# Layer 2 of a two-layer graph kernel: 69 of 79 fp32 tiles as three fp32r products each

### What is the reference?

```python
def layer1(x, item, adj, W_item, b_item, W_user, b_user):
    h = item @ W_item.T + b_item                     # 10000 x 128
    b = x @ W_user.T + b_user
    return relu(adj @ h + b)                         # adj is 10000 x 10000

def layer2(x, adj, W, a):
    Wh = x @ W
    e = leaky_relu(Wh @ a[:128] + (Wh @ a[128:]).T, 0.2)
    att = softmax(where(adj > 0, e, -9e15), axis=1)
    return elu(att @ Wh)

x = layernorm(x + layer1(x, item_feat, adj, W_item, b_item, W_user, b_user))
x = layernorm(x + layer2(x, adj, W, a))
```

### Which lines change?

For the 69 tiles that stand between the chunks of layer 1, ScalarE copies the weights (`prob_hi`) and, once for two tiles, the scaled rows (`right_hi`) into fp32r; VectorE subtracts to get the low parts (`prob_lo`, `right_lo`); and TensorE makes three fp32r products in place of one fp32 product, for each of the three column ranges. The copies and subtractions stand two chunks after the weights, the products three chunks after them (before: in the same chunk). `prob_hi` and `prob_lo` have one buffer each. The last ten tiles keep their fp32 products. The scratch for dynamic transfers is set to 1024.

```diff
@@ -112,6 +112,8 @@
 
 
 SLOTS, L2_REST = layer2_slots()
+HI_AFTER = 2
+ATTEND_AFTER = 3
 
 PAIRS = -(-STEPS // 2)
 RIGHT_SLOTS = {(OWN_BLOCKS, 17): 0, (OWN_BLOCKS, 19): 1, **{(OWN_BLOCKS + 1, 2 * j - 3): j for j in range(2, 2 * OWN_BLOCKS)},
@@ -140,6 +142,10 @@
         adj_hi = sb("adj_hi", [P, SPLIT, SUB * IB], F32R)
         adj_lo = sb("adj_lo", [P, SPLIT, SUB * IB], F32R)
         prob = sb("prob", [P, PROBS, OWN_PAD])
+        prob_hi = sb("prob_hi", [P, OWN_ROWS], F32R)
+        prob_lo = sb("prob_lo", [P, OWN_ROWS], F32R)
+        right_hi = sb("right_hi", [P, 4, D], F32R)
+        right_lo = sb("right_lo", [P, 4, D], F32R)
         h_sum = prob[:, :, :].rearrange("p b w -> p (b w)")[:, 0:H_SUMS * CH * D].rearrange("p (b w) -> p b w", b=H_SUMS)
         s_diag = prob[:, 1, 0:OWN_W]
         area_f = sb("area_f", [P, OWN_PAD])
@@ -242,6 +248,10 @@
         right_made = sem("right_made")
         mask_unpacked = sem("mask_unpacked")
         weights_made = sem("weights_made")
+        right_hi_made = sem("right_hi_made")
+        right_lo_made = sem("right_lo_made")
+        weights_hi_made = sem("weights_hi_made")
+        weights_lo_made = sem("weights_lo_made")
         step_contracted = sem("step_contracted")
         columns_summed = sem("columns_summed")
         x1_sum_product = sem("x1_sum_product")
@@ -492,6 +502,18 @@
                 if b < STEPS - 1:
                     mm.then_inc(step_contracted, 1)
 
+            def attend_split(b):
+                pe.wait_ge(right_lo_made, b // 2 + 1)
+                pe.wait_ge(weights_hi_made, b + 1)
+                for n, (lo, w) in enumerate(L2_COLS):
+                    nc.tensor.matmul(acc2[n][:, 0:w], right_hi[:, b % 4, :], prob_hi[:, lo:lo + w], start=b == 0, stop=False)
+                for n, (lo, w) in enumerate(L2_COLS):
+                    nc.tensor.matmul(acc2[n][:, 0:w], right_lo[:, b % 4, :], prob_hi[:, lo:lo + w], start=False, stop=False)
+                pe.wait_ge(weights_lo_made, b + 1)
+                for n, (lo, w) in enumerate(L2_COLS):
+                    mm = nc.tensor.matmul(acc2[n][:, 0:w], right_hi[:, b % 4, :], prob_lo[:, lo:lo + w], start=False, stop=False)
+                mm.then_inc(step_contracted, 1)
+
             pe.wait_ge(first_weights_loaded, 16 * 2)
             for g in range(H_LEAD):
                 h_group(g)
@@ -508,8 +530,8 @@
                     z_rows(k - 1)
                 if 0 < k <= OWN_BLOCKS and c == 13:
                     spread_scores(k - 1)
-                if (k, c) in SLOTS:
-                    attend(SLOTS[k, c])
+                if divmod(g - ATTEND_AFTER, NCH) in SLOTS:
+                    attend_split(SLOTS[divmod(g - ATTEND_AFTER, NCH)])
             attend(L2_REST)
             attend(L2_REST + 1)
             z_rows(NB - 1)
@@ -693,6 +715,22 @@
                 nc.vector.scalar_tensor_tensor(out=prob[:, b % PROBS, 0:OWN_ROWS], in0=f_row[:, 0:OWN_ROWS], scalar=c_col[:, b:b + 1],
                                                in1=unpacked[:, b % PROBS, :].bitcast(U8)[:, 0:OWN_ROWS],
                                                op0=ALU.max, op1=ALU.mult).then_inc(weights_made, 1)
+
+            def right_low(pair):
+
+                at = pair % 2 * 2
+                dve.wait_ge(right_hi_made, pair + 1)
+                nc.vector.tensor_tensor(right_lo[:, at:at + 2, :], x1[:, pair * 2 % RING:pair * 2 % RING + 2, :], right_hi[:, at:at + 2, :].bitcast(F32),
+                                        ALU.subtract).then_inc(right_lo_made, 1)
+
+            def weights_low(b):
+
+                if b % 2 == 0:
+                    right_low(b // 2)
+                dve.wait_ge(weights_hi_made, b + 1)
+                if b > 0:
+                    dve.wait_ge(step_contracted, b)
+                nc.vector.tensor_tensor(prob_lo[:, :], prob[:, b % PROBS, 0:OWN_ROWS], prob_hi[:, :].bitcast(F32), ALU.subtract).then_inc(weights_lo_made, 1)
 
             def empty_rows():
 
@@ -738,6 +776,8 @@
                     pack_byte(g - 1)
                 if (k, c) in SLOTS:
                     weigh(SLOTS[k, c])
+                if divmod(g - HI_AFTER, NCH) in SLOTS:
+                    weights_low(SLOTS[divmod(g - HI_AFTER, NCH)])
                 if g == CHUNKS - 3:
                     weigh(L2_REST)
             k = NB - 1
@@ -887,6 +927,20 @@
                 for b in range(lo, hi):
                     nc.scalar.activation(x1[:, b % RING, 0:D - 1], x1[:, b % RING, 0:D - 1], ACT.Copy, scale=ab_col[:, b:b + 1])
                 nc.scalar.copy(x1[:, lo % RING:lo % RING + hi - lo, D - 1:D], ab_col[:, lo:hi, None]).then_inc(right_made, 1)
+
+            def weights_high(b):
+
+                if b % 2 == 0:
+                    pair = b // 2
+                    act.wait_ge(right_made, pair + 1)
+                    if pair >= 2:
+                        act.wait_ge(step_contracted, 2 * pair - 2)
+                    at = pair % 2 * 2
+                    nc.scalar.copy(right_hi[:, at:at + 2, :], x1[:, pair * 2 % RING:pair * 2 % RING + 2, :]).then_inc(right_hi_made, 1)
+                act.wait_ge(weights_made, b + 1)
+                if b > 0:
+                    act.wait_ge(step_contracted, b)
+                nc.scalar.copy(prob_hi[:, :], prob[:, b % PROBS, 0:OWN_ROWS]).then_inc(weights_hi_made, 1)
 
             act.wait_ge(constants_made, 3)
 
@@ -912,6 +966,8 @@
                         own_factors()
                     if (k, c) in RIGHT_SLOTS:
                         right_factors(RIGHT_SLOTS[k, c])
+                    if divmod(g - HI_AFTER, NCH) in SLOTS:
+                        weights_high(SLOTS[divmod(g - HI_AFTER, NCH)])
             k = NB - 1
             relu(k)
             deviation(k)
@@ -998,7 +1054,7 @@
             "b_item": np.ascontiguousarray(b_item.reshape(1, D)),
             "b_user": np.ascontiguousarray(b_user.reshape(D, 1)),
         })
-    nc = _bacc.Bacc("TRN2", target_bir_lowering=False, num_devices=CORES)
+    nc = _bacc.Bacc("TRN2", target_bir_lowering=False, num_devices=CORES, dynamic_dma_scratch_size=1024)
     args = [nc.dram_tensor(f"in_{name}", a.shape, F32, kind="ExternalInput").ap() for name, a in in_maps[0].items()]
     out = nc.dram_tensor("out", [OWN_ROWS, D], F32, kind="ExternalOutput").ap()
     two_graph_layers(nc, *args, out)
```

### What does the profiler show before the change?

The page is one execution under the profiler, slowest core; times in us unless marked ns, Lnnn a source line. Parts: engine busy times, 40 slices in busy tenths (PEclk is TensorE's granted clock), DMA queues, the critical chain, the costliest instruction groups (busy, mean ns, idle before and its releaser), DMA issues.

```text
span 1366.1 us, 16419 instructions; the slowest of 8 cores (1362.7 to 1366.1 us)
## 1 busy us (share of the span) xinstructions
PE 1304.6 (95%) x5570; PEld 999.2 (73%) x5570; DVE 1223.4 (90%) x1632; ACT 988.0 (72%) x1172; POOL 193.3 (14%) x127
## 2 busy tenths in 40 slices
PE   5889999999999999999999999999999999999995
PEld 5656666766776777777777777777777777777773
DVE  4999999999988989899899898989999999999887
ACT  3888898999867766767767676767676767676653
POOL 2440202020120202020202020202020201102010
PEclk9999999999999999999999999999999999999998
DMA  8979999999999999999999999999999999999740
GB/s 250 323 243 311 320 337 320 338 326 342 326 341 330 320 322 320 323 313 330 308 327 322 324 306 336 304 337 304 336 314 325 309 331 311 327 314 321 247 147 19
DMA packets 63876, 416.82 MB, mean 305 GB/s; under 512 B 7246, under 2 KB 9264, under 8 KB 17584
## 3 DMA queue, kind: packets, MB, share of 16 engines
q1 hardware_dynamic: 63792, 415.77, 92.4%
HBM read 415.11 MB, written 0.64 MB: 304 GB/s over the span
## 4 chain that ended last, share of the span: by engine, by line
PE 66%; DMA 13%; DVE 11%; issue 5%; ACT 4%; SPq 0%; DVEq 0%; ACTq 0%
PE bank L442 17%; PE bank L437 17%; PE bank L438 17%; PE bank L488 12%; DMA area_r<-in_adj 12%; DVE adj_lo L555 8%; ACT adj_hi L836 2%; PE bank L473 1%; ACT mask_out L843 1%; PE bank L461 1%; DMA area_x<-in_item_t 1%; DVE nibble L579 1%; DVE halves L566 1%; DVE prob L693 0%; PE bank L411 0%
## 5 line engine op out<-in xcount | busy, mean ns | idle before, releaser
L836 ACT CAST adj_hi<-area_r 128x1024 fp32r<-128x1024 f32 (+2 forms) x800 | 790.0, 1018 | 334.9 <-PE bank L442 252.9
L555 DVE TENSOR_TENSOR adj_lo<-area_r,adj_hi 128x1024 fp32r<-128x1024 f32 (+1 forms) x780 | 920.6, 1218 | 106.5 <-ACT adj_hi L836 93.4
L437 PE MATMUL bank<-adj_hi,h_hi 128*128 128x512 f32 (+1 forms) x1560 | 624.0, 401 | 7.3 <-ACT adj_hi L836 7.0
L438 PE MATMUL bank<-adj_hi,h_lo 128*128 128x512 f32 (+1 forms) x1560 | 599.3, 385 | 0.0
L442 PE MATMUL bank<-adj_lo,h_hi 128*128 128x512 f32 (+1 forms) x1560 | 483.5, 391 | 20.8 <-DVE adj_lo L555 19.0
L442 PEld LDWEIGHTS bank<-adj_lo,h_hi 128*128 128x128 f32 x1560 | 282.5, 188 | 108.3 <-DVE adj_lo L555 56.8
L437 PEld LDWEIGHTS bank<-adj_hi,h_hi 128*128 128x128 f32 x1560 | 293.2, 188 | 74.0 <-ACT adj_hi L836 11.3
L438 PEld LDWEIGHTS bank<-adj_hi,h_lo 128*128 128x128 f32 x1560 | 293.3, 188 | 59.1 <-issue 4.3
L399 POOL TENSOR_TENSOR x_acc<-x_acc,area_x 128x128 f32<-128x128 f32 (+1 forms) x79 | 154.0, 1950 | 1081.6 <-DVE area_x L645 1077.0
L488 PE MATMUL bank<-prob,area_x 128*128 128x512 f32 (+2 forms) x474 | 178.7, 514 | 5.4 <-DVE prob L693 4.1
L488 PEld LDWEIGHTS bank<-prob,area_x 128*128 128x128 f32 (+1 forms) x474 | 88.5, 189 | 88.7 <-issue 81.9
(11 more groups left out here) (83 smaller groups left out, 305.7 us busy)
## 6 DMA issues: line engine op xcount, KB each, us to landing
area_r<-in_adj SPq DMA_DIRECT2D x361, 1024.0 KB, 7.8
area_r<-in_adj SPq DMA_DIRECT2D x19, 768.0 KB, 6.6
area_r<-in_adj_end SPq DMA_DIRECT2D x19, 544.0 KB, 4.6
x_t<-in_x_t SPq DMA_DIRECT2D x19, 256.0 KB, 9.2
area_x<-in_item_t SPq DMA_DIRECT2D x6, 768.0 KB, 10.3
area_x<-in_item_t SPq DMA_DIRECT2D x1, 448.0 KB, 8.0
area_r<-in_adj_end SPq DMA_DIRECT2D x1, 408.0 KB, 3.3
out<-area_r SPq DMA_DIRECT2D x1, 320.0 KB
```

The source lines that it names most:

```text
L437: nc.tensor.matmul(acc, h_hi[:, t, :], mine, start=t == 0, stop=False)
L438: nc.tensor.matmul(acc, h_lo[:, t, :], mine, start=False, stop=False)
L555: nc.vector.tensor_tensor(low[rows, b, 0:n], raw[rows, g % RAW, lo:lo + n], adj_hi[rows, b, 0:n].bitcast(F32), ALU.subtract).then_inc(lo_m ...
L836: nc.scalar.copy(adj_hi[:, b, 0:n], raw[:, g % RAW, lo:lo + n]).then_inc(hi_made, 1)
```

### How fast was the old version?

| what | value |
|---|---|
| time, median of 3 (lowest, highest) | 1375.07 us (1373.85, 1376.31) |
| span of the profiled execution, slowest core | 1366.1 us |
| spans of the 8 cores | 1362.7 to 1366.1 us |
| TensorE products busy | 1304.6 us (95%) |
| VectorE busy | 1223.4 us (90%) |
| ScalarE busy | 988.0 us (72%) |
| GpSimd busy | 193.3 us (14%) |
| read from HBM | 415.11 MB, 304 GB/s over the span |
| `L488`, fp32 products of layer 2 | 474 records, 178.7 us |
| `L693`, weights of layer 2 | 79 instructions, 120.1 us |

### What happened to the run time?

The kernel now needs 0.96% more time.

The changed kernel took 1387.41 us (median of 4, 1385.53 to 1391.02) against 1374.87 us before. The ratio is 1.0096, with a 95% interval of 1.0081 to 1.0112: 12.5 us slower. The forecast was 1417 us with a range of 1400 to 1436 us, so the direction held and the size did not: the loss is less than a third of the 42 us forecast.

The account below looks back on a forecast made before the run. VectorE was to become the bound at 68.0 us a block, 68.6 with idle time, against 65.6 before. 39 us over 13 blocks and about 3 us for the last block made 1375 plus 42, 1417 us, range 1400 to 1436.

Parts of the forecast that it names:

- the 42 us forecast: Whole run: a loss of 39 us over 13 blocks and about 3 us for the last block's four tiles.
- TensorE bounds the stage before, VectorE after: Stage with layer 2 tiles: TensorE busy without a gap before; VectorE, at 68.0 us a block, becomes the bound.
- TensorE saves 0.1 to 0.45 us a tile: Layer 2 tiles: nine fp32r products take 1.7 to 2.0 us against 2.13 us, saving at best 2 us a block.
- The smaller scratch costs nothing: Scratch for dynamic transfers: the smaller size should cost nothing, an estimate without a row.
- the room that was forecast: ScalarE in the layer 2 stage: gets about 7 us a block and has room, at 206 to 209 of 300 us.
- VectorE needs 68.0 us a block, 59.7 of before plus 8.3, and 0.6 us idle: Layer 2 stage: subtractions for five tiles add 8.3 us to VectorE's 59.7; new waits add 0.6 us idle a block.
- the base: VectorE in the layer 2 stage before the change: busy 59.7 us of each 65.6 us block.
- The strongest way to the other side: VectorE fits subtractions into 6 us idle a block, TensorE's 0.3 us a tile comes out: about 1357 us; chance of faster 0.04.
- 3 us a block: Layer 2 stage: 68.6 less 65.6 us a block, 39 us over 13 blocks.
- about 3 us: Last block of the layer 2 stage: its four tiles lose about 3 us.

### Why the direction was right and the size wrong

The main cause, stated outright: the split puts about 7.7 us of subtraction per block of 512 columns onto VectorE, which was busy for 59.8 of 65.67 us, so VectorE is full (299.4 of 300 us) and bounds the stage in TensorE's place. With 64 of the 1250 columns subtracted, and everything else as in the change, the kernel took 1352.24 us in place of 1387.41 us. With all copies, subtractions and waits of the change but the fp32 products of before, it took 1387.86 us. What decides the size is then a sum on VectorE that ends close to the old bound: 65.3 us of own work, 1.0 us that GpSimd's four adds take from it and 0.15 us idle, 66.45 us a block against TensorE's 65.67 us before.

- **TensorE bounds the stage before, VectorE after: right.** TensorE went from 300 to 292.5 us busy in 300, and VectorE's idle time ahead of its low parts from 52.7 to 2.1 us in 600.
- **TensorE saves 0.1 to 0.45 us a tile: right.** It is 0.34 us, and it comes out only when VectorE has room: with 64 columns subtracted an undisturbed block takes 63.97 us, 1.70 below 65.67. The weight loads around one tile, 1.85 against 2.13 us, gave only 0.28 us of it.
- **The smaller scratch costs nothing: right.** Alone it gave a ratio of 1.0000 (0.9988 to 1.0012). ScalarE had the room that was forecast (231 of 300 us).
- **VectorE needs 68.0 us a block, 59.7 of before plus 8.3, and 0.6 us idle: wrong, and this is the step that failed.** The three terms measured 58.6, 7.7 and 0.15 us, 66.45 in sum. The 1250 columns were priced at 1.5 us in proportion to 1.20 us for 1024 columns, which was VectorE's busy time for each such instruction before (429.8 us for 357), in a queue with gaps. That comes out at about the length of the new instruction; but in a full queue the next one starts before the last one ends. VectorE's timeline in the changed kernel shows the step:

```profile
809.84 1.46 DVE L733 TENSOR_TENSOR prob_lo<-prob,prob_hi 128x1250 fp32r<-128x1250 f32 x1
811.21 4.62 DVE L577 TENSOR_TENSOR adj_lo<-area_r,adj_hi 128x1024 fp32r<-128x1024 f32 x4
815.75 0.48 DVE L699 TENSOR_TENSOR unpacked<-packed,bit_of 128x313 uint32<-128x313 uint32 x1
...
823.22 0.41 DVE L723 TENSOR_TENSOR right_lo<-area_x,right_hi 128x256 fp32r<-128x256 f32 x1
823.55 1.45 DVE L733 TENSOR_TENSOR prob_lo<-prob,prob_hi 128x1250 fp32r<-128x1250 f32 x1
```

The 1250 columns take 1.37 us from start to start (811.21 less 809.84), not 1.46; 1024 columns take 1.135 us (4.54 for four), not 1.20 or 1.23; the 256 columns take 0.33 us (823.22 to 823.55). Five times 1.37 plus 2.5 times 0.33 is 7.7 us. The Trainium skill, "Vector Engine (DVE) Microarchitecture Reference", section "Measured stream behaviour on trn2", gives 1.0417 ns per column plus about 75 ns per instruction after queue overlap; as an estimate from these figures that is 1.38 and 1.14 us. The trace agrees, with 1.37 and 1.135 us.

- **The same mistake sat in the base.** The 59.7 us were busy time of a queue with gaps, and an instruction that is followed by a gap counts with its whole length, while in a full queue its end is covered by the next one. Without the adds, the changed kernel's VectorE is busy for 597.1 of 600 us, 65.3 us of each 65.61 us block; less the 7.7 us added that leaves 57.6 us, and with the adds' 1.0 us 58.6 us, 1.1 less than the busy time of before made it look.
- **The strongest way to the other side named the right mechanism and the wrong size.** It had VectorE fit the subtractions into its idle time, and about 1357 us. Back-to-back instructions do shrink VectorE's work, by 1.7 us a block against the forecast, but another 2.5 us (66.45 less 63.97) would have been needed to free TensorE's gain. Its time was also added up a little short: 0.3 us for 69 tiles is 20.7 us, which gives 1354 us. The kernel with 64 columns subtracted, which does have the room, took 1352.24 us.
- **Not seen at all: GpSimd.** Its adds take about 1 us a block from VectorE in both kernels. Before, VectorE's 6 us of idle time hid it (without the adds the kernel before took 1373.93 in place of 1374.53 us). With a full VectorE it is paid in whole: the changed kernel without the adds took 1373.70 us, no different from before, and its undisturbed blocks fell from 66.45 to 65.44 us. So the 12.5 us can be read as VectorE's own work eating TensorE's gain almost to the last (65.44 against 65.67 us a block), and the collisions on top. Both parts are needed: without the collisions there is no loss, and with room on VectorE the collisions cost next to nothing.
- **The sum over the run.** Twelve blocks at 0.8 us are 9.9 us on core 2, where the forecast had 3 us a block, and the end gave 2.9 us. The end holds the rest of the thirteenth block and the block of 272 columns with the last four split tiles; for the latter alone the forecast had about 3 us.

### What carries over to other kernels?

Price work that is added to an engine by its start-to-start step in a full stretch, and take the engine's base from steps too: busy time read while an engine still waits overstates what it needs once it is full, here by 1.1 us of 59.7. When one engine's gain is bought with work on a second one at 91%, the second's sum against the first's old bound is the whole answer, and a few tenths of a microsecond a block decide the sign; so count what a third engine takes from it, too. A cheap way to see the gain that is hidden is to shrink only the added work and leave all waits as they are.

### What did the runs show of the hardware that was not expected?

GpSimd's adds and VectorE's instructions with two inputs in SBUF hold each other up. Timeline of the changed kernel beside one block's four adds, VectorE and GpSimd, each line from a narrow window:

```profile
807.57 2.35 DVE L577 TENSOR_TENSOR adj_lo<-area_r,adj_hi 128x1024 fp32r<-128x1024 f32 x2
807.73 8.81 POOL L409 TENSOR_TENSOR x_acc<-x_acc,area_x 128x128 f32<-128x128 f32 x1 [53.01 <-DVE area_x L667]
```

```profile
816.14 1.72 DVE L715 SCALAR_TENSOR_TENSOR prob<-area_f,c_col,unpacked 128x1250 f32<-128x1250 f32 x1
817.79 1.48 DVE L577 TENSOR_TENSOR adj_lo<-area_r,adj_hi 128x1024 fp32r<-128x1024 f32 x1
818.27 2.73 POOL L409 TENSOR_TENSOR x_acc<-x_acc,area_x 128x128 f32<-128x128 f32 x2
819.20 1.48 DVE L577 TENSOR_TENSOR adj_lo<-area_r,adj_hi 128x1024 fp32r<-128x1024 f32 x1
820.60 0.42 DVE L692 TENSOR_TENSOR ab_col<-a_col,bit_inv 128x4 f32<-128x4 f32 x1
```

The first add takes 8.81 us, while VectorE runs eight instructions beside it at their usual lengths; 1.33 us is the shortest add there. Then VectorE loses: 1.72 in place of 1.51 us, twice 1.48 in place of 1.21, and 0.42 in place of 0.15, together 1.0 us. Why the first add gets through where it does (816.54, inside an instruction of VectorE) isn't shown: VectorE has no gap there. In the kernel before, the first add took 3.64 us, and VectorE lost about as much, with lines of this kind:

```profile
795.46 3.64 POOL L399 TENSOR_TENSOR x_acc<-x_acc,area_x 128x128 f32<-128x128 f32 x1 [57.81 <-DVE area_x L645]
801.51 1.48 DVE L555 TENSOR_TENSOR adj_lo<-area_r,adj_hi 128x1024 fp32r<-128x1024 f32 x1
802.91 0.74 DVE L677 TENSOR_TENSOR unpacked<-packed,bit_of 128x313 uint32<-128x313 uint32 x1
```

The Trainium skill, "SBUF — State Buffer", section "Who interferes with whom", says that a VectorE instruction with two SBUF inputs contends with a GpSimd instruction that reads SBUF, since its second input comes through an interface that both share. The traces agree that the two contend, with about 13 us for 79 adds of 128 columns once VectorE is full. Width decides what an add takes from VectorE, but not how long the add itself lasts: at 8 columns VectorE got back most of its 1 us a block, yet four adds took 22.7 us a block, against 13.3 to 13.6 us at 128, and the wait for them made the kernel 10 us slower (1397.66 us). Why narrow adds last longer wasn't tried and stays open.
